# Storing y in whole rows from x's own space, and cutting the last 8 tiles of x off as a load of their own

## The diff under test

A half of x is loaded in three chunks of 40, 32 and 8 tiles. The outputs of the first half are written to `y_sb` as before, and those of the second half to `x_sb`, whose tiles have all been used by then; so ScalarE no longer waits for stores. A 128-row tile of y is stored in one transfer of 40.8 KB rows, except for the first tile of the second half, which is stored in two (16.4 KB and 24.4 KB rows). One semaphore counts all stores.

```diff
-CHUNKS = 2
-CHUNK = TILES // CHUNKS
+CUTS = [0, 40, 72, TILES]
+CHUNKS = len(CUTS) - 1
...
-PIECES = [(0, 3), (3, 5)]
+PIECES = [[[(0, STRIPS)], [(0, STRIPS)]], [[(0, 2), (2, STRIPS)], [(0, STRIPS)]]]
...
+        y_home = [y_sb, x_sb[:, :].rearrange("p (b v) -> p b v", b=BTILES)]
...
-                    sp.dma_start(x_sb[:, c * CHUNK * HB:(c + 1) * CHUNK * HB],
-                                 x[half, :, c * CHUNK * HB:(c + 1) * CHUNK * HB]).then_inc(x_loaded[c], 16)
+                    begin, end = CUTS[c] * HB, CUTS[c + 1] * HB
+                    sp.dma_start(x_sb[:, begin:end], x[half, :, begin:end]).then_inc(x_loaded[c], 16)
+            stores = 0
             for half in range(HALVES):
                 for b in range(BTILES):
-                    for s, (first, last) in enumerate(PIECES):
+                    for first, last in PIECES[half][b]:
                         begin, end = first * STRIP, min(last * STRIP, VOCAB)
 
                         sp.wait_ge(logits_free, PAIR_BUFFERS + half * HALF_PAIRS
                                    + (b * STRIPS + last) * PAIRS)
                         sp.dma_start(y[half, b, :, begin:end],
-                                     y_sb[:, b, begin:end]).then_inc(y_stored[b][s], 16)
-            for b in range(BTILES):
-                for s in range(len(PIECES)):
-                    sp.wait_ge(y_stored[b][s], 16 * HALVES)
+                                     y_home[half][:, b, begin:end]).then_inc(y_stored, 16)
+                        stores += 1
+            sp.wait_ge(y_stored, 16 * stores)
...
-                    for t in range(c * CHUNK, (c + 1) * CHUNK):
+                    for t in range(CUTS[c], CUTS[c + 1]):
...
-                for b in range(BTILES):
-                    for s, (first, last) in enumerate(PIECES):
-                        if half > 0:
-                            act.wait_ge(y_stored[b][s], 16 * half)
-                        for m in range(first * PAIRS, last * PAIRS):
-                            n = b * STRIPS * PAIRS + m
-                            act.wait_ge(logits_ready, half * HALF_PAIRS + n + 1)
-                            nc.scalar.activation(
-                                y_sb[:, b, m * PAIR * BANK:(m + 1) * PAIR * BANK],
-                                logits_ps[:, n % PAIR_BUFFERS, :, :],
-                                ACT.Sigmoid).then_inc(logits_free, 1)
+                for n in range(HALF_PAIRS):
+                    b, m = n // (STRIPS * PAIRS), n % (STRIPS * PAIRS)
+                    act.wait_ge(logits_ready, half * HALF_PAIRS + n + 1)
+                    nc.scalar.activation(
+                        y_home[half][:, b, m * PAIR * BANK:(m + 1) * PAIR * BANK],
+                        logits_ps[:, n % PAIR_BUFFERS, :, :],
+                        ACT.Sigmoid).then_inc(logits_free, 1)
```

More of the change, by code:

```diff
@@ L23 @@
 HALF_PAIRS = BTILES * STRIPS * PAIRS
-PIECES = [(0, 3), (3, 5)]
-assert CHUNK % GROUPS == 0 and HALF_PAIRS % PAIR_BUFFERS == 0
+PIECES = [[[(0, STRIPS)], [(0, STRIPS)]], [[(0, 2), (2, STRIPS)], [(0, STRIPS)]]]
+assert HALF_PAIRS % PAIR_BUFFERS == 0 and TILES * HB == BTILES * STRIPS * STRIP
 F32 = mybir.dt.float32
@@ L70, in autoencoder @@
         logits_free = sem("logits_free")
-        y_stored = [[sem(f"y_stored{b}{s}") for s in range(len(PIECES))] for b in range(BTILES)]
+        y_stored = sem("y_stored")
         MASK_STEPS = 1 + GROUPS
```

## The program it belongs to

```python
h = jax.nn.sigmoid(x @ w + b)      # x [512, 10202], w [10202, 32], b [32]
y_pred = jax.nn.sigmoid(h @ w.T)   # y [512, 10202]
```

## Where the time went without the edit

| | |
|---|---|
| median of 3 runs | 109.42 us (109.37 to 109.46) |
| profiled execution, its own time | 108.98 us |
| its span in the profile | 107.0 us |
| busy: TensorE, ScalarE, VectorE | 61.7, 39.3, 3.9 us |
| moved by the DMA engines | 43.21 MB, 404 GB/s over the span |
| read from HBM, written to HBM | 22.28 MB, 20.89 MB |
| the queue of all loads and stores | 1872 packets, 95.7% of 16 engines' span |

### Profiler output for the unedited kernel

One profiled execution on the slowest core, in us unless ns is written; L12 is line 12 of the kernel. 1 busy time (PEld: TensorE's weight loads), 2 busy tenths in 40 slices (PEclk: granted clock), 3 DMA queues, 4 the chain that ended last, 5 costly groups with the idle time before them and its releaser, 6 DMA issues.

```text
span 107.0 us, 1172 instructions
## 1 busy us (share of the span) xinstructions
PE 61.7 (58%) x504; PEld 27.3 (25%) x504; DVE 3.9 (4%) x5; ACT 39.3 (37%) x44; POOL 2.1 (2%) x11
## 2 busy tenths in 40 slices
PE   0068001994009977999999999699999900000000
PEld 0067000451004433333333564333333200000000
DVE  0007300000000010000000000100000000000000
ACT  4000000000000004999999500199999990000000
POOL 5200000000000000000000000000000000000000
PEclk9999955569965699999999999999999995555555
DMA  3999989997999889999959999999999999999980
GB/s 80 402 498 490 429 352 444 490 490 337 389 490 490 368 383 475 460 398 398 460 227 420 432 411 407 465 441 401 434 442 438 423 396 437 422 441 419 410 340 30
DMA packets 1874, 43.21 MB, mean 404 GB/s; under 512 B 208, under 2 KB 208, under 8 KB 208
## 3 DMA queue, kind: packets, MB, share of 16 engines
q1 hardware_dynamic: 1872, 43.18, 95.7%
HBM read 22.28 MB, written 20.89 MB: 404 GB/s over the span
## 4 chain that ended last, share of the span: by engine, by line
PE 32%; DMA 28%; ACT 17%; issue 2%; ACTq 1%; DVE 1%; SPq 1%
DMA x_sb<-x 28%; ACT y_sb L184 16%; PE logits_ps L150 16%; PE logits_ps L133 15%; PE logits_ps L140 1%; ACT h_sb L175 1%; ACTq L33 1%; DVE partial_sb L165 1%; SPq L85 0%; SPq L80 0%; ACTq L174 0%
## 5 line engine op out<-in xcount | busy, mean ns | idle before, releaser
L184 ACT ACTIVATE y_sb<-logits_ps 128x1024 f32<-128x1024 f32 x40 | 36.9, 1125 | 2.5 <-PE logits_ps L150 2.5
L150 PE MATMUL logits_ps<-wT_sb,h_sb 32*128 32x512 f32 x160 | 33.9, 634 | 1.6 <-ACT h_sb L175 1.2
L133 PE MATMUL logits_ps<-x_sb,wb_sb 128*32 128x256 f32 x320 | 22.6, 450 | 14.9 <-DMA x_sb<-x 14.9
L133 PEld LDWEIGHTS logits_ps<-x_sb,wb_sb 128*32 128x32 f32 x320 | 11.5, 129 | 26.0 <-DMA x_sb<-x 15.6
L150 PEld LDWEIGHTS logits_ps<-wT_sb,h_sb 32*128 32x128 f32 x160 | 11.5, 183 | 23.1 <-ACT y_sb L184 20.6
L175 ACT ACTIVATE h_sb<-logits_ps,wb_sb 128x256 f32<-128x256 f32 x2 | 0.9, 474 | 44.2 <-PE logits_ps L140 44.2
L121 PE MATMUL logits_ps<-ident,wb_sb 128*128 128x128 f32 x20 | 3.9, 380 | 6.4 <-DMA wb_sb<-wb 6.4
L121 PEld LDWEIGHTS logits_ps<-ident,wb_sb 128*128 128x128 f32 x20 | 3.7, 207 | 6.4 <-issue 6.4
L160 DVE COPY wT_sb<-logits_ps 128x1024 f32<-128x1024 f32 (+1 forms) x3 | 3.0, 1044 | 8.7 <-PE logits_ps L121 8.7
L165 DVE COPY partial_sb<-logits_ps 128x256 f32<-128x256 f32 x2 | 0.8, 424 | 54.6 <-PE logits_ps L133 54.6
L140 PE MATMUL logits_ps<-partial_sb,join 128*128 128x256 f32 x4 | 1.4, 431 | 1.1 <-DVE partial_sb L165 1.1
## 6 DMA issues: line engine op xcount, KB each, us to landing
x_sb<-x SPq DMA_DIRECT2D x4, 5120.0 KB, 18.7
y<-y_sb SPq DMA_DIRECT2D x4, 3072.0 KB, 17.3
y<-y_sb SPq DMA_DIRECT2D x4, 2029.0 KB, 18.5
wb_sb<-wb SPq DMA_DIRECT2D x1, 1280.5 KB, 5.5
```

The costliest lines, as they stand in the source:

```text
L133: step = nc.tensor.matmul(partial_ps[g * D:(g + 1) * D, :], wb_sb[:, t * D:(t + 1) * D], x_sb[:, t * HB:(t + 1) * HB], start=t < GROUPS, s ...
L150: step = nc.tensor.matmul(logits_ps[:, n % PAIR_BUFFERS, i, :], h_sb[rows, b * P:(b + 1) * P], wT_sb[rows, j * BANK:(j + 1) * BANK], start ...
L184: nc.scalar.activation(y_sb[:, b, m * PAIR * BANK:(m + 1) * PAIR * BANK], logits_ps[:, n % PAIR_BUFFERS, :, :], ACT.Sigmoid).then_inc(logi ...
```

## Expected

It took the DMA transfers, not an engine, to bound the kernel. Store rows (minus 0.5 us), load rows (plus 0.3) and closing waits (under 0.1) summed to 0.2 to 0.3 us off 109.42: 109.15 us, range 108.5 to 109.7.

## Measured

Run time stayed within half a per cent, down by 0.31%.

The change makes the kernel faster by 0.3%: 108.72 us median (22 runs) against 109.06 us for the kernel before in the same runs; ratio 0.9969, 95% interval 0.9957 to 0.9981, that is 0.34 us (0.21 to 0.47).

A forecast was written before the change was run, and what follows sets the result against it.

The forecast's parts named there:

- The transfers bound the kernel, and earlier outputs gain nothing at the end: Load and store stretches: DMA engines 1.02 to 1.05 busy; last store queues behind transfers to about 104 us, so no gain.
- Outputs some 5 us earlier: Each half: TensorE does 32 of 40 tiles while the last 8 arrive, so hidden layer and outputs come some 5 us earlier.
- The sum: Whole kernel: store rows minus 0.5 us, load rows plus 0.3, closing waits under 0.1; 0.2 to 0.3 us off 109.42.
- Price of a row, 20 ns, from the 1.4% between the rates of loads and stores: Loads and stores: if row count explains the 1.4% rate difference, a row costs about 20 ns on its engine.
- Idle time at the switch from loads to stores, which might grow with the row: Switch to stores: idle 0.8 us might grow to 1.5 us with the first row, giving about 109.75 us; slower's chance 0.2.
- The uneven finish, which longer rows might worsen: End of the stores: a larger gain could need the 16 engines' uneven finish to shrink; longer rows could worsen it.
- only deepen a queue that never runs dry: Store queue: earlier outputs and ScalarE's dropped waits for old stores only deepen it, so no gain at the end.

## Afterwards

### Why the prediction was right, and where it was not

It forecast 109.15 us, 0.25% below the 109.42 us known then, and the kernel measured 108.72 us against 109.06 us, 0.31% below. The direction and the size came out right.

The main cause of the measured gain is that y is stored in fewer, longer rows. With the store rows put back and everything else kept, the changed kernel took 109.02 us, the time of before (ratio 1.0000). With the new stores and x loaded in two parts as before it took 108.08 us (0.9927). So the gain is the stores', and the split of the loads takes part of it away. Putting the rows back also brought the first store forward, from 48.0 to 42.9 us, so that run alone doesn't single out the rows.

That it is the rows shows in the stretch from 60 to 100 us, where the DMA engines do nothing but store. With 64 rows on each engine they moved 428.8 GB/s, with the 40 of the change 431.4, and with 160 they moved 418.7, and that kernel took 110.16 us. What its packets at the meeting of loads and stores took too long was the same 0.91 us per engine as in the changed kernel, so its 120 rows more cost the 1.44 us, 12 ns each; the 24 rows that the change saves are then 0.29 us. The records of single packets agree: the median of a 24.6 KB row is 912 ns, of a 16.2 KB row 609 ns, of a 40.8 KB row 1509 ns, so one row in place of two saves 12 ns.

Point by point:

- **The transfers bound the kernel, and earlier outputs gain nothing at the end.** Right. With the second half's outputs put back into the old buffer, behind waits for the stores, the last output came 6.7 us later and the kernel took 108.77 us, against the changed kernel's 108.72. The headline of the change, y in x's space, has no part in the gain that these runs can show.
- **Outputs some 5 us earlier.** They came 3.3 us earlier. The split was to let TensorE do 32 of the last 40 tiles while the last 8 arrive. It started on them 2.6 us sooner (29.43 us in place of 32.03), but the last 8 tiles landed only 2.5 us after that, and its work on the 40 takes 6.25 us. So most of the work still stands behind the last landing. The sum had no term for this.
- **Price of a row, 20 ns, from the 1.4% between the rates of loads and stores.** The mechanism was right, the size too high: 12 ns by the run with short rows. The sum was 24 fewer store rows (minus 0.5 us) and 16 more load rows (plus 0.3 us). They are minus 0.29 us and, with 8 ns for a load row (1213 + 309 ns for 32 and 8 KB against 1514 ns for 40 KB), plus 0.13 us. That is 0.16 us net, and the measured 0.34 us (0.21 to 0.47) is more. The errors of the two terms offset each other in the sum, and the rest comes from somewhere else, so that the number came out so near is in part luck.
- **Idle time at the switch from loads to stores, which might grow with the row.** Misread. The 0.59 share from 53 to 55 us wasn't idle time, for the view counts a packet where it begins. With each packet spread over its time the DMA engines are busy throughout 46 to 58 us, and move 4.70 MB in place of the 5.16 MB that 430 GB/s would give. Packets took longer, up to 3.0 us for 40 KB. And with longer store rows the loss didn't grow: 4.78 MB after. In the profiled runs this is 0.2 us, a likely part of the rest of the gain; one execution of each kernel is too little to call it shown.
- **The uneven finish, which longer rows might worsen.** It did get worse in the profiled runs: the last engine landed 2.2 us behind the mean of the 16, 1.8 us before. The longer rows are not the likely cause, for with them and x in two loads it was 1.7 us; the kernels whose engines never ran dry and that have a load of 8 tiles had 2.1 to 2.4 us. This too rests on one execution of each.
- **Earlier outputs "only deepen a queue that never runs dry".** This is the step that failed. They cause no gain, but they do no harm only if the moment of the first store's issue is of no account, and it is: in the changed kernel, with its first store held back by 3.4 us (51.4 us in place of 48.0) and nothing else moved, the kernel took 107.60 us, ratio 0.9857 (0.9816 to 0.9898), against 0.9969 (0.9957 to 0.9981). What the packets at the meeting of loads and stores took beyond their median fell from 0.91 to 0.40 us per engine. So the split of the first half's loads, which makes the outputs 3.3 us earlier, hides much of what the change could bring: with the split in the second half only the kernel took 108.15 us (0.9898), its first store at 51.8 us; with the split in the first half only it took 108.78 us (0.9961), its first store at 47.8 us.

What stays open is why. Two kernels don't fit a plain rule "later is better": the changed kernel with its first store at 49.6 us took 108.57 us, no better than at 48.0 us, and the kernel before with its first store at 51.2 us took 108.86 us (0.9988, interval 0.9964 to 1.0011), hardly better than at 47.6 us, although in its profiled run the packets' excess over their median fell from 1.15 to 0.60 us. The kernel before differs from the changed kernel in its shorter rows and in a second store right behind the first. And the kernel with the new stores and x in two loads, 108.08 us with its first store at 50.5 us, had an excess of 0.89 us, hardly less than the changed kernel; its trace shows a more even finish in place of a better meeting. The Trainium skill, page "DMA: Bandwidth & Descriptors", section "Two DMAs through the same engine are not ordered", says that descriptors of one queue start in order but are pipelined, and that an engine's reading and writing sides are separate queues. A store's reads could then begin beside a load's writes. In the kernel before the load packets take longer from 50.8 us on, and the first store packet is recorded at 54.9 us, which agrees with that; no run here shows it directly.

### What to carry to other kernels

Where a queue is full from start to end, count rows and multiply by a price measured in the same kernel. Look then at the meeting of loads and stores as bytes over a stretch several packets long, each packet spread over its time, and not as a busy share over one or two: here busy engines moved up to 11% less (4.60 MB in place of 5.16). And a part that is off the path, such as outputs that are ready sooner, may not be free when it brings a transfer's issue forward into another transfer; hold the issue back and time it.

### What the runs showed of the hardware

- By the packets' medians, two store rows of 24.6 and 16.2 KB take 12 ns more of an engine's time than one of 40.8 KB, and two load rows of 32 and 8 KB take 8 ns more than one of 40 KB. With 8 KB store rows, 120 rows more on each engine cost 1.44 us of 109, again 12 ns a row, and the stores' rate fell from 431.4 to 418.7 GB/s; the medians of those packets, four of 316 ns and one of 311 ns against 1509 ns, would make it 16 ns.
- At the change from loads to stores the 16 DMA engines were busy throughout and yet moved 4.60 to 5.09 MB in 12 us, where 430 GB/s would give 5.16: a loss of 0.2 to 1.3 us. The kernel that moved least is the one with only the first half's loads split and its first store at 47.8 us, the one that moved most is that with only the second half's split and its first store at 51.8 us. In the changed kernel alone, 3.4 us of delay took it from 4.78 to 5.01 MB.
- Each engine gets the same rows, yet they finish apart: the last landings of the 16 were 2.5 us apart before and 2.8 us after. They were 1.7 us apart where the faster engines had run dry for a time, and that kernel took 108.77 us against 108.72. The slowest engine sets the end; what the others lose is free.
